# Two attention-and-experts layers on one core: the first loads issued from two queues, the first fillers dropped, the clearings on GpSimd put behind a wait, and a new order of events

**Profiler page.** The page is one execution under the profiler, slowest core; times in us unless marked ns, Lnnn a source line. Parts: engine busy times, 40 slices in busy tenths (PEclk is TensorE's granted clock), DMA queues, the critical chain, the costliest instruction groups (busy, mean ns, idle before and its releaser), DMA issues.

```text
span 290.6 us, 7187 instructions
## 1 busy us (share of the span) xinstructions
PE 254.7 (88%) x2591; PEld 187.8 (65%) x2591; DVE 228.9 (79%) x674; ACT 150.3 (52%) x340; POOL 112.6 (39%) x138
## 2 busy tenths in 40 slices
PE   4757799689998968999999999687999999999994
PEld 4644446567765824565547676564569989669994
DVE  3789978785979899948996776997999976686433
ACT  2330286337657510583718787126754578645661
POOL 5592067819293920000101011322145773533641
PEclk9988799779999997999999999869999999999999
DMA  6922034603345210111001101010013020220121
GB/s 199 340 85 64 7 121 139 190 28 110 109 137 172 84 45 1 56 42 31 9 5 29 41 5 38 2 29 2 3 70 151 0 111 5 111 111 2 58 91 37
DMA packets 16762, 20.85 MB, mean 72 GB/s; under 512 B 1908, under 2 KB 13304, under 8 KB 16728
## 3 DMA queue, kind: packets, MB, share of 16 engines
q1 hardware_dynamic: 16728, 20.40, 21.5%
HBM read 11.41 MB, written 0.52 MB: 41 GB/s over the span
## 4 chain that ended last, share of the span: by engine, by line
PE 37%; DVE 20%; issue 4%; ACT 2%; POOL 1%; DVEq 0%; ACTq 0%
DVE MX L1595 7%; PE ps L986 5%; PE ps L988 4%; PE ps L987 4%; PE ps L1165 4%; PE ps L1283 3%; PE ps L1135 3%; PE ps L1313 2%; PE ps L1137 2%; DVE stat L1543 1%; DVE X L1579 1%; DVE room L1765 1%; ACT room L1366 1%; PE ps L1069 1%; PE ps L1136 1%
## 5 line engine op out<-in xcount | busy, mean ns | idle before, releaser
L1366 ACT ACTIVATE room<-ps 128x384 f32<-128x384 f32 (+1 forms) x96 | 44.5, 532 | 13.6 <-PE ps L1137 7.3
L1595 DVE TENSOR_REDUCE MX<-ps 128x8 f32<-128x512 f32 (+2 forms) x80 | 49.8, 682 | 1.9 <-PE ps L1107 1.4
L958 POOL TENSOR_TENSOR wl<-wraw,wh 128x512 f16<-128x512 f32 (+2 forms) x30 | 34.4, 1174 | 33.1 <-DVE wh L1480 33.1
L815 POOL TENSOR_TENSOR room<-room 128x512 f16<-128x512 f32 x28 | 32.4, 1163 | 36.6 <-ACT room L1412 36.4
L932 POOL TENSOR_SCALAR rstd<-mv 128x2 f32<-128x2 f32 x28 | 7.4, 265 | 78.0 <-DVE mv L1546 77.8
L1765 DVE TENSOR_TENSOR room<-ps,hr 128x512 f32<-128x512 f32 x28 | 19.0, 685 | 13.6 <-ACT hr L1406 11.6
L997 PE MATMUL ps<-cst 128*128 128x128 f32 x100 | 22.3, 371 | 7.0 <-DMA cst<-in_const 4.1
L997 PEld LDWEIGHTS ps<-cst 128*128 128x128 f32 x100 | 19.6, 277 | 9.4 <-DVE MX L1595 4.6
L1406 ACT ACTIVATE hr<-ps 128x512 f32<-128x512 f32 x28 | 16.8, 599 | 14.4 <-PE ps L988 11.8
L1412 ACT CAST room<-room 128x512 f16<-128x512 f32 x28 | 17.3, 620 | 10.8 <-DVE room L1765 9.4
L1050 PE MATMUL ps<-cst,lnx 128*128 128x128 f32 x64 | 13.4, 293 | 9.6 <-issue 3.1
(11 more groups left out here) (224 smaller groups left out, 732.3 us busy)
## 6 DMA issues: line engine op xcount, KB each, us to landing
wraw<-in_weights SPq DMA_DIRECT2D x8, 768.0 KB, 4.2
wraw<-wh SPq DMA_DIRECT2D x6, 384.0 KB, 3.0
wraw<-wl SPq DMA_DIRECT2D x6, 384.0 KB, 3.7
QS<-tH SPq DMA_DIRECT2D x24, 64.0 KB, 2.0
QS<-tL SPq DMA_DIRECT2D x12, 64.0 KB, 2.0
hr<-xs SPq DMA_DIRECT2D x12, 64.0 KB, 1.9
rowb<-in_rows SPq DMA_DIRECT2D x1, 708.0 KB, 3.8
wraw<-in_weights SPq DMA_DIRECT2D x1, 576.0 KB, 6.3
```

Source lines behind the costliest of these rows:

```text
L815: return engine.tensor_tensor(hlo[:, g, k % NPV, :], hh[:, g, k % 2, :], hhi[:, g, k % NPV, :], ALU.subtract)
L958: nc.gpsimd.tensor_tensor(wl[:, cols], wraw[:, i % 2, first:end], wh[:, cols], ALU.subtract).then_inc(w_ready, 1)
L1366: nc.scalar.activation(probabilities(a, b, u), src[:, 0:width], ACT.Exp, scale=SCALE[a]).then_inc(pr_ready, 1)
L1595: nc.vector.tensor_reduce(o, v, AX_X, ALU.max).then_inc(max_read, 1)
```

**Timings so far.**

| what | value |
|---|---|
| median of three runs | 294.77 us (292.86 to 295.01) |
| the profiled execution's own time | 292.43 us |
| its span in the profile | 290.6 us |
| TensorE busy | 254.7 us (88%) |
| VectorE busy | 228.9 us (79%) |
| ScalarE busy | 150.3 us (52%) |
| GpSimd busy | 112.6 us (39%) |
| filler matmuls and others of line 997 | 22.3 us in 100 matmuls |
| TensorE's wait for the first constants | 4.1 us |

**Reference program.**

```python
x = x + L0_xattn(layernorm(x), ctx)     # 16 heads over 64 context tokens, q/k/v/o with biases
x = x + L0_ffn(layernorm(x))            # 8 experts of 128, sigmoid gates of the top 2, and a shared one:
#   hidden = square(relu(x @ w1[e].T)); out = sum_e gate[e] * (hidden @ w2[e].T) + shared
x = x + L1_xattn(layernorm(x), ctx)     # masked self-attention (256 keys), LN, cross-attention (64 keys),
#   c = LN(2c); f = relu(c @ Wf + bf); LN(c + f)
x = x + L1_ffn(layernorm(x))            # 8 classes by a router of softmax; top 1 of 7 experts of 512, and a
#   shared one: (x @ up * silu(x @ gate)) @ down, the routed one times 2 * probability

def L0_xattn(query, ctx):
    q, k, v = query @ Wq.T + bq, ctx @ Wk.T + bk, ctx @ Wv.T + bv
    A = softmax(q @ k.T / sqrt(8))      # by head
    return (A @ v) @ Wo.T + bo
```

**Change tried.** The first load of each kind moves. Before, SyncE issued the context, the constants, the first weights and both halves of x one after the other. Now SyncE issues the first half of x, then the constants, then the second half of x, while ScalarE's queue issues the context and the first weights. TensorE puts no fillers ahead of the transpose of the context. GpSimd's event `kbs_zero` (two memsets of the later key blocks and one of the values' tile) and its events `bo_add` (x plus a bias row) wait until VectorE has made the first key blocks. The assumed arrival of x is 4.5 and no longer 7.0, `GROUP_LEAD` is 147.3 and no longer 135.3, and all numbers of `PRESSING` are new, so each engine has a new order from the first event to the last, and new fillers.

```diff
-GROUP_LEAD = 135.3
+GROUP_LEAD = 147.3
...
-ARRIVES = {"ctx": 4.5, "masks1": 5., "bias": 7., ("split", 0): 5.5, "split": 14.0, ("ln_stats", "x0"): 7.0, "bo_add": 10.0, "kbs_zero": 8.5}
+ARRIVES = {"ctx": 4.5, "masks1": 5., "bias": 7., ("split", 0): 5.5, "split": 14.0, ("ln_stats", "x0"): 4.5, "bo_add": 10.0, "kbs_zero": 8.5}
...
-    ('whole', 'o2', 3): 1456, ('xsplit', None, 0): -500, ('xsplit', None, 2): 1457,
+    ('whole', 'o2', 3): 1592, ('xsplit', None, 0): 1163, ('xsplit', None, 2): -2572,
...
-            sp.dma_start(cx, ctx.rearrange("(t p) d -> p t d", p=P)).then_inc(in_ctx, 16)
+            xg = x.rearrange("(g t p) d -> p g t d", g=G, p=P)
+            sp.dma_start(X[:, 0], xg[:, 0]).then_inc(in_x[0], 16)
             sp.dma_start(cst[:], const).then_inc(in_cst, 16)
-            piece(0)
-            xg = x.rearrange("(g t p) d -> p g t d", g=G, p=P)
-            for g in range(G):
-                sp.dma_start(X[:, g], xg[:, g]).then_inc(in_x[g], 16)
+            sp.dma_start(X[:, 1], xg[:, 1]).then_inc(in_x[1], 16)
             sp.dma_start(K4[3:P:4], fill[1, :, 0:QUADS * B * SC]).then_inc(in_kc, 16)
...
                 elif kind == "kbs_zero":
+                    pool.wait_ge(kb_ready, nth[("kblocks", 0, 0)])
                     for i in range(2):
                         nc.gpsimd.memset(kbs[:, i].bitcast(U32), 0).then_inc(zeroed, 1)
...
                 elif kind == "bo_add":
+                    pool.wait_ge(kb_ready, nth[("kblocks", 0, 0)])
                     pool.wait_ge(in_x[e[1]], 16)
...
-                if e in idle:
+                if e in idle and kind != "ctx":
                     keep_running(e)
...
         def _(sc):
             step = [0]
+            sc.dma_start(cx, ctx.rearrange("(t p) d -> p t d", p=P)).then_inc(in_ctx, 16)
+            sc.dma_start(wraw[:, 0, 0:USED[0]], weights[:, 0:USED[0]]).then_inc(in_w[0], 16)
             for e in orders["act"]:
```

More of the change, by code:

```diff
@@ L57 @@
 LEVEL = 4096.0
-ARRIVES = {"ctx": 4.5, "masks1": 5., "bias": 7., ("split", 0): 5.5, "split": 14.0, ("ln_stats", "x0"): 7.0, "bo_add": 10.0, "kbs_zero": 8.5}
+ARRIVES = {"ctx": 4.5, "masks1": 5., "bias": 7., ("split", 0): 5.5, "split": 14.0, ("ln_stats", "x0"): 4.5, "bo_add": 10.0, "kbs_zero": 8.5}
 PRESSING = {
[3 rows of a table removed]
-    ('bias', None, 0): -1858, ('bias_split', None, 0): -1723, ('bo_add', None, 0): 2963, ('bo_add', None, 2): -1104,
[4 rows of a table removed]
[L69 to L73, removed]
[28 rows of a table removed]
[L102 to L106, removed]
[3 rows of a table removed]
[L110 to L122, removed]
-    ('pv', 2, 3): 2404, ('rank', None, 0): 1383, ('rank', None, 2): -1629, ('scores', 0, 0): -2977,
-    ('scores', 0, 1): 1848, ('scores', 0, 2): 207, ('scores', 0, 3): 2565, ('scores', 1, 0): -1287,
-    ('scores', 1, 1): -2826, ('scores', 1, 2): -2819, ('scores', 1, 3): -2679, ('scores', 2, 0): 2810,
-    ('scores', 2, 1): -2921, ('scores', 2, 2): 2444, ('scores', 2, 3): 195, ('slots', None, 0): -2021,
-    ('sort_high', None, 0): 3000, ('sort_high', None, 2): 1910, ('sort_low', None, 0): 575,
-    ('sort_low', None, 2): 2592, ('spill', None, 0): -2806, ('spill', None, 2): -2311, ('split', 0, 0): 2737,
-    ('split', 1, 0): -2967, ('split', 10, 0): -1153, ('split', 2, 0): -2883, ('split', 3, 0): 1729,
-    ('split', 4, 0): 3000, ('split', 5, 0): -557, ('split', 6, 0): 2935, ('split', 7, 0): -1109,
-    ('split', 8, 0): -1571, ('split', 9, 0): -3000, ('split_low', 1, 0): 2772, ('split_low', 10, 0): 2774,
-    ('split_low', 2, 0): -962, ('split_low', 3, 0): -2446, ('split_low', 4, 0): 640, ('split_low', 5, 0): 3000,
-    ('split_low', 6, 0): -2995, ('split_low', 7, 0): 2942, ('split_low', 8, 0): 592, ('split_low', 9, 0): 1321,
-    ('spots', None, 0): 1463, ('spots', None, 2): 956, ('spread', None, 0): 1401, ('spread', None, 2): -1016,
[16 rows of a table removed]
-    ('vctx', None, 0): -3000, ('whole', 'c', 0): 2273, ('whole', 'c', 1): -2501, ('whole', 'c', 2): -2352,
[3 rows of a table removed]
-    ('whole', 'o2', 3): 1456, ('xsplit', None, 0): -500, ('xsplit', None, 2): 1457,
[3 rows of a table added]
+    ('bias', None, 0): -2465, ('bias_split', None, 0): 388, ('bo_add', None, 0): 861, ('bo_add', None, 2): 2895,
[4 rows of a table added]
+    ('down1', None, 2): -1548, ('downr', None, 0): 2662, ('downr', None, 2): 2187, ('fetch', None, 0): 1626,
+    ('fetch', None, 2): -2753, ('gate0', None, 0): 3000, ('gate0', None, 2): 2481, ('gate1', None, 0): 2960,
+    ('gate1', None, 2): 2293, ('hi1', False, 0): -307, ('hi1', False, 2): -108, ('hi1', True, 0): -1256,
+    ('hi1', True, 2): 3000, ('kblocks', 0, 0): 654, ('kblocks', 1, 0): -2673, ('kblocks', 1, 1): 744,
+    ('kblocks', 1, 2): 539, ('kblocks', 1, 3): -290, ('kblocks', 2, 0): -1195, ('kbs_zero', None, 0): -2996,
[29 rows of a table added]
+    ('load', 3, 0): -3000, ('load', 4, 0): -1486, ('load', 5, 0): -2551, ('load', 6, 0): -1869, ('load', 7, 0): -590,
+    ('load', 8, 0): 2191, ('load', 9, 0): 624, ('masks1', None, 0): -1681, ('max', 0, 0): 3000, ('max', 0, 1): -2270,
+    ('max', 0, 2): 976, ('max', 0, 3): -1395, ('max', 1, 0): -896, ('max', 1, 1): -2933, ('max', 1, 2): -807,
+    ('max', 1, 3): 602, ('max', 2, 0): 2202, ('max', 2, 1): 1588, ('max', 2, 2): -1426, ('max', 2, 3): -2308,
[4 rows of a table added]
+    ('nat', 'q2', 2): -1563, ('nat', 'q2', 3): -1229, ('negmax', 0, 0): -512, ('negmax', 0, 1): -563,
+    ('negmax', 0, 2): 3000, ('negmax', 0, 3): 1310, ('negmax', 1, 0): -1738, ('negmax', 1, 1): 3000,
+    ('negmax', 1, 2): -2951, ('negmax', 1, 3): 2364, ('negmax', 2, 0): 543, ('negmax', 2, 1): 2163,
+    ('negmax', 2, 2): -220, ('negmax', 2, 3): -463, ('o_take', 0, 0): 2948, ('o_take', 0, 1): -947,
+    ('o_take', 0, 2): 1004, ('o_take', 0, 3): -480, ('o_take', 1, 0): -1112, ('o_take', 1, 1): -1477,
+    ('o_take', 1, 2): 81, ('o_take', 1, 3): -1827, ('o_take', 2, 0): -2941, ('o_take', 2, 1): 2111,
+    ('o_take', 2, 2): 2907, ('o_take', 2, 3): 2747, ('onehot', None, 0): -707, ('onehot', None, 2): 133,
+    ('onehot_t', None, 0): 2940, ('onehot_t', None, 2): -2614, ('out_norm', 0, 0): 1976, ('out_norm', 0, 1): -2035,
+    ('out_norm', 0, 2): -561, ('out_norm', 0, 3): 3000, ('out_norm', 1, 0): 2330, ('out_norm', 1, 1): 864,
+    ('out_norm', 1, 2): 2794, ('out_norm', 1, 3): -2999, ('out_norm', 2, 0): 278, ('out_norm', 2, 1): -53,
[3 rows of a table added]
+    ('rank', None, 0): 1194, ('rank', None, 2): -175, ('scores', 0, 0): 1206, ('scores', 0, 1): 1598,
+    ('scores', 0, 2): -263, ('scores', 0, 3): -246, ('scores', 1, 0): 1460, ('scores', 1, 1): -965,
+    ('scores', 1, 2): -3000, ('scores', 1, 3): -2273, ('scores', 2, 0): 2430, ('scores', 2, 1): -2546,
+    ('scores', 2, 2): -1349, ('scores', 2, 3): 1017, ('slots', None, 0): -1391, ('sort_high', None, 0): 2911,
+    ('sort_high', None, 2): 2749, ('sort_low', None, 0): 1397, ('sort_low', None, 2): 2886,
+    ('spill', None, 0): -2746, ('spill', None, 2): 247, ('split', 0, 0): 3000, ('split', 1, 0): -2456,
+    ('split', 10, 0): 2725, ('split', 2, 0): -2883, ('split', 3, 0): 3000, ('split', 4, 0): 451,
+    ('split', 5, 0): -2488, ('split', 6, 0): -1623, ('split', 7, 0): -3000, ('split', 8, 0): -1796,
+    ('split', 9, 0): -2935, ('split_low', 1, 0): 2641, ('split_low', 10, 0): 3000, ('split_low', 2, 0): 784,
+    ('split_low', 3, 0): -2823, ('split_low', 4, 0): -139, ('split_low', 5, 0): 2843, ('split_low', 6, 0): 2935,
+    ('split_low', 7, 0): -1990, ('split_low', 8, 0): -955, ('split_low', 9, 0): 160, ('spots', None, 0): 1239,
+    ('spots', None, 2): -549, ('spread', None, 0): 1930, ('spread', None, 2): 900, ('square', 'f', 0): -1430,
[20 rows of a table added]
+    ('xsplit', None, 0): 1163, ('xsplit', None, 2): -2572,
```

**Outcome.** New time over old: 0.9887, so faster.

| | before | after |
|---|---|---|
| median of three runs | 294.77 us (292.86 to 295.01) | 290.25 us (289.84 to 290.98) |
| the profiled execution's own time | 292.43 us | 290.98 us |
| its span | 290.6 us | 289.2 us |
| TensorE busy | 254.7 us | 253.9 us |
| matmuls of the fillers' line | 100, 22.3 us | 78, 18.1 us |

The ratio of after to before is 0.9887, with a 95% interval from 0.9843 to 0.9932; the quotient of the two medians is 0.9847, inside it. A landmark is the start of an operation in one profiled execution. The two profiled executions differ by less (1.4 us of span) than the medians (4.5 us), and at the last landmark they are 1.65 us apart, so the landmarks explain the start well and the whole gain only in part. The other two runs of after had spans of 288.0 and 288.3 us.

A forecast was written before the change was run, and what follows sets the result against it. The serial chain ahead of the first row maxima was taken to bound the start: 1.5 + 2.8 + 1.6 = 5.9 us gained, 0.5 us taken off, so 294.8 becomes 289.4, forecast as 289 us, range 283.5 to 294.5.

The forecast's parts named there:

- The terms for VectorE: Before the first row maxima: without GpSimd's clearings beside them, a 128x128 operation gains 2.8 us, three block copies 1.6 us.
- The term for the loads: At the start: context transposes about 4 us sooner without fillers, x sooner too; 1.5 us counted because DMA engines are busy.
- the fillers end late: TensorE's start: 4.64 us of fillers delay the context's transposes to near 9.1 us, though constants were there at 4.07.
- The take-off for the clearings: Beside the maxima: moved clearings can stretch VectorE's work and delay GpSimd for expert weights' low halves; 0.5 us taken off.
- The new order was counted as nothing: Whole kernel: the new order of all events counts as nothing, give or take 4 us.
- The rival: Late, with only the second group left: gaps cost 9 us against 6 gained, 298 us; slower by over 1%: 0.12.

**Why the forecast of 289 us held, and where its sum was wrong.**

**The main cause.** The kernel is faster because GpSimd's bias sums and memsets no longer run beside VectorE's operations ahead of the first row maxima. With the two waits of GpSimd alone, and the loads, the fillers and the order as before, the kernel took 290.69 us against 293.66 on the same chip, a ratio of 0.990 (0.9865 to 0.9934); the whole change gave 0.9887 (0.9843 to 0.9932), so that no part of the gain is shown to need anything but the waits. With the two waits taken out of the changed kernel it took 293.08 us, a ratio of 0.997 (0.9948 to 0.9991). Whether the wait ahead of the bias sums or the one ahead of the memsets gives more wasn't tried.

**The number held in part by luck.** 289 us were forecast in a range from 283.5 to 294.5, and 290.25 us were measured. The gain of 1.13% is just over the 1% that the forecast gave a chance of 0.68, and its interval reaches from 0.7% to 1.6%. The range was wide, and the sum inside it was wrong in three of its terms, which partly made up for each other. At the first row maxima 5.9 us of gain were forecast and 4.58 came (25.44 to 20.86): in single profiled executions, 4.99 us by the waits, 1.73 us lost by adding the loads and leaving the fillers out, and 1.32 us won by putting the new order on top. After the next step of VectorE only 2.93 us of the 4.58 were left.

**The terms for VectorE were right, a little small.** The forecast had 2.8 us for the operation that GpSimd held up and 1.6 us for the block copies, 4.4 us in all. With the waits alone the operation of 3.12 us took 0.34, and the block copies started 3.07 us sooner (20.56 to 17.49). The four copies took 1.70 us where they had taken 3.62, 1.92 us less; the forecast had counted only three of the four, and guessed their time without GpSimd as half. Together that is the 4.99 us by which the first maxima came sooner (25.44 to 20.45).

The Trainium skill, on the page "SBUF — State Buffer", section "Who interferes with whom", explains which operations suffer: VectorE and GpSimd share one pair of SBUF ports, taken whole for the length of an instruction; copies, casts and `tensor_scalar` of VectorE can take it, and `tensor_reduce` on this chip never does. The traces agree on each: four copies at 3.62 us beside a memset against 1.70 without, a `tensor_scalar` pair at 1.90 against 0.25, and all 80 maxima of the changed kernel between 0.658 and 0.696 us although some ran beside memsets. The pair held up to 1.90 us ended at 25.87 us, just behind the memset's end at 25.82.

**The term for the loads had the wrong sign.** The forecast counted 1.5 us of gain for loads from two queues and no fillers ahead of the context. As they were arranged, they cost time. With both added to the waits, in the old order, the first maxima came 1.73 us later (22.18 against 20.45) and the ratio was 0.9952 and not 0.990, though the two intervals overlap. With both added to the new order without the waits they came 1.37 us later (26.38 against 25.01). What failed is the step from "the fillers end late" to "the chain starts sooner". The context was indeed transposed at 5.26 us and not at 8.50, but before the change VectorE had waited only 1.21 us for it, so little was to be won there, and two things got worse.

The first is the constants. Issued at 1.23 us in both kernels, they now landed behind half of x, after 4.0 us in flight and not 2.8, and VectorE's whole start waits for them. With the constants put back in front of x, and the other queue's loads still beside them, they took 3.1 us and were there at 4.02 us, the first maxima started 1.30 us sooner (19.56 against 20.86) and the kernel took 288.08 us, a ratio of 0.9796 (0.9762 to 0.9830).

The second is TensorE's speed. In the old order the late constants had cost only about 0.33 us by 14.7 us of the start; the rest of the 1.73 us came between there and 18.9 us. In that stretch TensorE's matmuls of 256 columns followed each other every 0.21 us (the 1.2 GHz level) with the new loads and without the fillers, and every 0.11 us (2.4 GHz) with the waits alone, where TensorE had been busy with fillers from 4.09 us on. So the fillers that seemed to be in the way probably had a use. New loads with the fillers kept weren't tried, so how the cost divides between the two stays open.

The Trainium skill, on the page "DMA: Bandwidth & Descriptors", section "Issuing engines are not separate DMA queues", says that transfers issued by several engines run on the same 16 DMA engines and interleave, and that only the issuing time is saved. The trace agrees: the context took 3.5 us to land from the second queue, with half of x issued by SyncE at the same moment, and 2.3 us from the one queue, where nothing was issued beside it.

**The take-off for the clearings was too small.** The forecast took off 0.5 us for what the moved clearings would stretch. In the changed kernel they fell on the step from the maxima to their float16 half, which took 1.90 us where it takes 0.25, so 1.65 us were gone right after the first maxima. With the memsets held back until that step was over, the step took 0.25 us again and the kernel 287.94 us, a ratio of 0.9809 (0.9762 to 0.9857); that interval and the changed kernel's overlap a little. Both cures together, the memsets held back and the constants first, weren't tried. The profile before would have shown the collision: released at the end of the block copies (24.18 us), the bias sums (2.53 us) and the memsets of the key blocks (3.71 us) run until about 30.4 us, and the step behind the five maxima comes at 28.55.

**A lower clock took another part in the profiled execution.** At the four matmuls that spread the first group's gates, the changed kernel was 2.51 us ahead (60.21 against 62.72 us), and at the first group's experts only 0.72 us. Between the two, the same matmuls of 512 columns run at different speed. Timeline of TensorE before, then after:

```profile
64.32 0.38 PE L986 MATMUL ps<-tH,wh 128*128 128x512 f16 x1
64.53 0.38 PE L987 MATMUL ps<-tL,wh 128*128 128x512 f16 x1
```

```profile
62.74 0.63 PE L987 MATMUL ps<-tH,wh 128*128 128x512 f16 x1
63.17 0.63 PE L988 MATMUL ps<-tL,wh 128*128 128x512 f16 x1
```

They follow each other every 0.21 us before and every 0.43 us after, the 2.4 and the 1.2 GHz level, and the granted clock of 50 to 64 us was 0.76 before and 0.51 after. The other two runs of the changed kernel had a mean clock of 0.957, that of the profile before, and spans 0.9 and 1.2 us shorter than the profiled 289.2, so this loss is not in every execution to the same extent.

**The new order was counted as nothing, and by itself it gives some.** Put alone into the kernel before it took 292.38 us against 293.66, a ratio of 0.9945 (0.9919 to 0.9971), with only 0.43 us of it at the first maxima. On top of the waits and the new loads it brought the first maxima forward by 1.32 us (22.18 to 20.86), but the last add of the shared part by only 0.09 us (264.82 to 264.73). The counts don't simply add: 1.0% for the waits and 0.55% for the order would make more than the 1.13% measured, and the difference is of the size of what the loads cost (0.5% in the old order). Which swaps of the order bring its gain, and how much of it is the clock (0.976 in its profiled execution, the fastest of ten, and 0.957 before), stays open.

The rival, that the order and the longer lead would open gaps late and cost more than the start gains, so that the time is 298 us, did not come: with the order alone the ratio's whole interval lies below 1.

**What to carry to other kernels.**

Off-path work on GpSimd is not free while VectorE is on the critical path: look for VectorE operations of a known short form that suddenly take microseconds, see which GpSimd row ends when they end, and place the memsets beside VectorE's reductions from PSUM, which they left alone here. When such work is moved, read off what VectorE does in its new place, since it will be held up there as it was in the old one. When loads are spread over two queues, the one that everything waits for must still be issued first: behind half of x the constants took 4.0 us to land, ahead of it 3.1 us. Before fillers are dropped, the spacing of the matmuls behind them is worth a look: without the first fillers, and with the new loads, it was 0.21 us here and not 0.11.

**What the runs showed that I had not expected.**

- Without the first fillers and with the new loads, TensorE's matmuls ran at half speed until 18.66 us, while the granted clock of the windows read 1.00. The spacing of equal matmuls showed it, and that column did not.
- A memset of GpSimd, which reads nothing, held up two VectorE operations of 128x16 elements for 1.65 us, yet left reductions of 128x512 elements beside it at 0.68 us each.
- A wait of 2.43 us of TensorE for the maxima was followed by a clock of 0.57 from 26 to 34 us in the changed kernel. With the memsets held back until the step behind the maxima was over, the wait was gone and the clock there was 1.00. With the constants first the wait was 2.42 us and the clock 0.83, so the wait alone doesn't set how long the clock stays low.
- A load of 128 KB took longer to land from a second queue (3.5 us and not 2.3), both with half of x and with the constants issued by the first queue at the same moment, 0.72 us.
